# Attention-gated recurrent unit: history and targets in one transfer of 40 KB rows, two buffers in place of four

### What is the reference?

```python
aw = einsum('bti,hi->bth', targets, W_w) + W_b
att = softmax(sum(aw * history, -1, keepdims=True), axis=1)      # over the 200 steps
xu, xr, xg = (history @ w.T + b for the three input gates)

def step(h, xs):
    xu_t, xr_t, xg_t, a_t = xs
    u = sigmoid(xu_t + h @ hu_w.T + hu_b) * a_t
    r = sigmoid(xr_t + h @ hr_w.T + hr_b)
    g = tanh(xg_t + r * (h @ hg_w.T + hg_b))
    return (1.0 - u) * h + u * g
h = scan(step, zeros, steps 0..199)
out = concatenate([h, targets[:, 0]], -1) @ ln2_w.T + ln2_b
```

### Which lines change?

History and targets of ten steps lie side by side in HBM, so that a partition's row is 10 x 2 x 512 values (40 KB), and one transfer of 5.24 MB brings them into one of two buffers; the two take as much memory as the eight did. A buffer is refilled when all its ten units have been scored. The last chunk comes in three pieces (five, three and two steps). The separate copy of the first two steps' history is gone: ScalarE and GpSimd split it from the first chunk of each group, and the first buffer's refill waits for that. The opening of the recurrence stands two iterations (40 units) earlier. In the recurrence history comes into the history halves of the pair buffers, in rows of 2 KB.

```diff
-def bass_attention_gru(nc, hist, targ, targ0, x_open_hbm, w_att_in, w_all, out):
-    G, CH, H, _, N = hist.shape
-    T = CH * TC
+def bass_attention_gru(nc, pair, targ0, w_att_in, w_all, out):
+    G, CH, H, _, _, N = pair.shape
+    AC = 2 * TC
+    T = CH * AC
     KB = N // P
-    BUFS = 4
-    BODY = BUFS * TC
+    BUFS = 2
+    BODY = BUFS * AC
...
-    PIECES = ((0, 3), (3, TC))
+    HIST, TARG = 0, 1
+    TAILS = ((0, 5), (5, 8), (8, AC))
     EARLY = 2
+    OPEN = A_ITERS - 4
...
-        hist_buf = [sb(f"hist_buf{i}", [P, TC, N]) for i in range(BUFS)]
-        targ_buf = [sb(f"targ_buf{i}", [P, TC, KB, P]) for i in range(BUFS)]
+        pair_buf = [sb(f"pair_buf{i}", [P, AC, 2, N]) for i in range(BUFS)]
...
-        x_open = sb("x_open", [P, EARLY, G, N])
...
-            return hist_buf[2 * g + t // TC % 2][:, t % TC, :]
+            return pair_buf[g][:, t % AC, HIST, :]
...
-            def load_hist(b, g, c, q):
-                part = slice(*PIECES[q])
...
-            def refill(i, b, g):
-                for q, (_, end) in enumerate(PIECES):
-                    used = 2 * (g * T - BODY + b * TC + end)
-                    sp.wait_ge(a_v, i * (2 * BODY) + used)
-                    load_hist_at(b, g, i * BUFS + b, q)
-                    sp.wait_ge(a_dots, i * (2 * BODY) + (V_BANKS + used))
-                    load_targ_at(b, g, i * BUFS + b, q)
+            def load_pair(b, g, c):
+                sp.dma_start(pair_buf[b][:, :, :, :], pair[g, c, :, :, :, :]).then_inc(pair_in[b], DMA)
+
+            def load_pair_at(b, g, c):
+                sp.dma_start(pair_buf[b][:, :, :, :],
+                             pair[g, bass.ds(c, 1), :, :, :, :].rearrange("a p t w n -> p (a t) w n"))\
+                    .then_inc(pair_in[b], DMA)
+
+            def load_x(g, c):
+                part = slice(c * TC, (c + 1) * TC)
+                sp.dma_start(pair_buf[g][:, part, HIST, :], pair[g, 0, :, part, HIST, :]).then_inc(x_in[g][c], DMA)
+
+            def load_x_at(g, i, c):
+                part = slice(c * TC, (c + 1) * TC)
+                sp.dma_start(pair_buf[g][:, part, HIST, :],
+                             pair[g, bass.ds(i, 1), :, part, HIST, :].rearrange("a p t n -> p (a t) n"))\
+                    .then_inc(x_in[g][c], DMA)
+
+            def free(i, b, g):
+                if b == 0:
+                    sp.wait_ge(xl_done, EARLY * (g + 1))
+                sp.wait_ge(a_dots, i * (2 * BODY) + (2 * (g * T - BODY + (b + 1) * AC) + V_BANKS))
...
-                for q in range(len(PIECES)):
-                    load_hist(b, 0, b, q)
-                    load_targ(b, 0, b, q)
+                load_pair(b, 0, b)
             sp.dma_start(w_nat[:, :], w_all).then_inc(weights_in, DMA)
-            sp.dma_start(x_open[:, :, :, :], x_open_hbm).then_inc(x_open_in, DMA)
...
-                    refill(i, b, 0)
+                    free(i, b, 0)
+                    load_pair_at(b, 0, i * BUFS + b)
             for b in range(BUFS):
-                for q, (_, end) in enumerate(PIECES):
-                    sp.wait_ge(a_v, 2 * (T - BODY + b * TC + end))
-                    load_hist(b, 1, b, q)
-                    sp.wait_ge(a_dots, 2 * (T - BODY + b * TC + end) + V_BANKS)
-                    load_targ(b, 1, b, q)
-            with nc.Fori(1, A_ITERS, engines=(ENGINE.SP,), hint_back_edge=True) as i:
+                free(A_ITERS, b, 0)
+                load_pair(b, 1, b)
+            with nc.Fori(1, A_ITERS - 1, engines=(ENGINE.SP,), hint_back_edge=True) as i:
                 for b in range(BUFS):
-                    refill(i, b, 1)
+                    free(i, b, 1)
+                    load_pair_at(b, 1, i * BUFS + b)
+            for b in range(BUFS - 1):
+                free(A_ITERS - 1, b, 1)
+                load_pair(b, 1, CH - BUFS + b)
+            free(A_ITERS - 1, BUFS - 1, 1)
+            for (begin, end), landed in zip(TAILS, [pair_in[BUFS - 1]] + tail_in):
+                sp.dma_start(pair_buf[BUFS - 1][:, begin:end, :, :], pair[1, CH - 1, :, begin:end, :, :])\
+                    .then_inc(landed, DMA)
...
-            for b in (0, 2):
-                sp.wait_ge(a_v, 2 * (UNITS - BODY + (b + 1) * TC))
-                load_chunk(b, b // 2, b % 2)
+            for g in range(G):
+                sp.wait_ge(a_v, 2 * (UNITS - BODY + g * AC + TC))
+                load_x(g, 0)
...
-                        load_chunk_at(2 * g + c, g, i * 2 + c)
+                        load_x_at(g, i, c)
...
-            for j in range(EARLY * G):
-                split_low(j, j, x_open[:, j // G, j % G, :])
+            for g in range(G):
+                for t in range(EARLY):
+                    split_low(EARLY * g + t, t * G + g, pair_buf[0][:, t, HIST, :])
...
-                b = j // TC
-                for q, (begin, _) in enumerate(PIECES):
-                    if j % TC == begin:
-                        pe.wait_ge(hist_in[b][q], (i + (first // BODY + 1)) * DMA)
+                b = j // AC
+                if j % AC == 0:
+                    pe.wait_ge(pair_in[b], (i + (first // BODY + 1)) * DMA)
                 for h in range(2):
                     v = ring[2 * (j % 2) + h]
                     pe.wait_ge(a_dots, i * (2 * BODY) + (2 * (first + j) + h + 1))
                     for k in range(2):
                         last = nc.tensor.matmul(v[:, k * VC:k * VC + P + 1],
-                                                hist_buf[b][:, j % TC, (2 * h + k) * P:(2 * h + k + 1) * P],
+                                                pair_buf[b][:, j % AC, HIST, (2 * h + k) * P:(2 * h + k + 1) * P],
...
-            with nc.Fori(1, A_ITERS - 2, engines=(ENGINE.PE,), hint_back_edge=True) as i:
+            with nc.Fori(1, OPEN, engines=(ENGINE.PE,), hint_back_edge=True) as i:
...
-                unit_a(T, A_ITERS - 2, j, v_ring)
+                unit_a(T, OPEN, j, v_ring)
             pe.wait_ge(r_done, G)
             pe.wait_ge(u_done, G)
             for j in range(BODY):
                 if j == TC:
-                    pe.wait_ge(a_dots, 2 * (UNITS - BODY) + V_BANKS)
+                    pe.wait_ge(a_dots, 2 * (T + (OPEN + 1) * BODY) + V_BANKS)
                     mark_written(1)
                     candidate_of_history(0, 0)
                 if j == 2 * TC:
                     candidate_of_history(1, 1)
                     update_of_history(2, 2)
-                unit_a(T, A_ITERS - 1, j, v_last)
+                unit_a(T, OPEN + 1, j, v_last)
+            for j in range(BODY):
+                unit_a(T, OPEN + 2, j, v_last)
+            for j in range(BODY):
+                for q in range(2):
+                    if j == BODY - AC + TAILS[q + 1][0]:
+                        pe.wait_ge(tail_in[q], DMA)
+                unit_a(T, OPEN + 3, j, v_last)
...
+            def split_early(g):
+                act.wait_ge(pair_in[0], (g * A_ITERS + 1) * DMA)
+                for t in range(EARLY):
+                    nc.scalar.activation(x_hi[t * G + g][:, :], pair_buf[0][:, t, HIST, :], ACT.Copy).then_inc(xh_done, 1)
+
+            split_early(0)
...
-                            in1=targ_buf[b][:, j % TC, k, :], scale=1.0, scalar=v[:, m * VC + P:m * VC + P + 1],
+                            in1=pair_buf[b][:, j % AC, TARG, k * P:(k + 1) * P], scale=1.0, scalar=v[:, m * VC + P:m * VC + P + 1],
...
-        "in_hist": hist.reshape(GROUPS, N, T // TC, TC, P).transpose(0, 2, 4, 3, 1),
-        "in_targ": targ.reshape(GROUPS, N // P, P, T // TC, TC, P).transpose(0, 3, 2, 4, 1, 5),
+        "in_pair": np.stack([hist.reshape(GROUPS, N, T // AC, AC, P).transpose(0, 2, 4, 3, 1),
+                             targ.reshape(GROUPS, N // P, P, T // AC, AC, P).transpose(0, 3, 2, 4, 1, 5)
+                             .reshape(GROUPS, T // AC, P, AC, N)], axis=4),
         "in_targ0": targ[:, 0, :].reshape(GROUPS, N, P).transpose(2, 0, 1),
-        "in_x_open": hist[:, 0:2, :].reshape(GROUPS, N, 2, P).transpose(3, 2, 0, 1),
```

More of the change, by code:

```diff
@@ L110, in bass_attention_gru @@
         targ0_in = sem("targ0_in")
-        x_open_in = sem("x_open_in")
+        tail_in = [sem(f"tail_in{q}") for q in range(2)]
+        x_in = [[sem(f"x_in{g}{c}") for c in range(2)] for g in range(G)]
         w_hi_ready = sem("w_hi_ready")
@@ L114, in bass_attention_gru @@
         bias_ready = sem("bias_ready")
-        hist_in = [[sem(f"hist_in{b}{q}") for q in range(len(PIECES))] for b in range(BUFS)]
-        targ_in = [[sem(f"targ_in{b}{q}") for q in range(len(PIECES))] for b in range(BUFS)]
+        pair_in = [sem(f"pair_in{b}") for b in range(BUFS)]
         a_v = sem("a_v")
@@ L240, in _ @@
                 .then_inc(att_in[1][0], DMA)
-            for b in (1, 3):
-                sp.wait_ge(a_v, 2 * (UNITS - BODY + (b + 1) * TC))
-                load_chunk(b, b // 2, b % 2)
+            for g in range(G):
+                sp.wait_ge(a_v, 2 * (UNITS - BODY + (g + 1) * AC))
+                load_x(g, 1)
             for g in range(G):
```

(26 more changed lines are left out.)

### What does the profiler show before the change?

The page is one execution under the profiler, slowest core; times in us unless marked ns, Lnnn a source line. Parts: engine busy times, 40 slices in busy tenths (PEclk is TensorE's granted clock), DMA queues, the critical chain, the costliest instruction groups (busy, mean ns, idle before and its releaser), DMA issues.

```text
span 2207.9 us, 35354 instructions
## 1 busy us (share of the span) xinstructions
PE 2133.8 (97%) x10424; PEld 1756.6 (80%) x10424; DVE 1795.0 (81%) x5257; ACT 1231.3 (56%) x2023; POOL 1020.0 (46%) x805
## 2 busy tenths in 40 slices
PE   7888898898999999999999999999999999999999
PEld 7777787787888888888888888888888888888886
DVE  7889898888777777777777777777777777777777
ACT  0000000004777777777777777777777777777776
POOL 0000000002666666666666666666666666666665
PEclk9999999999999999999999999999999999999999
DMA  9999999998432332342342343333233234234220
GB/s 394 415 414 414 414 414 414 414 414 321 151 145 95 129 156 95 119 166 95 119 164 97 119 147 115 109 138 132 96 136 148 95 126 159 95 119 166 95 96 10
DMA packets 70471, 422.82 MB, mean 192 GB/s; under 512 B 7832, under 2 KB 7960, under 8 KB 49832
## 3 DMA queue, kind: packets, MB, share of 16 engines
q1 hardware_dynamic: 70440, 422.45, 49.5%
HBM read 421.07 MB, written 1.34 MB: 191 GB/s over the span
## 4 chain that ended last, share of the span: by engine, by line
PE 76%; DMA 18%; DVE 4%; SPq 1%; issue 1%; ACT 0%; POOL 0%; DVEq 0%
DMA targ_buf<-in_targ 17%; PE xg_ps L351 4%; PE u_ps L351 4%; PE r_ps L353 4%; PE r_ps L352 4%; PE u_ps L353 4%; PE r_ps L351 4%; PE u_ps L352 4%; PE xg_ps L353 4%; PE xg_ps L352 4%; PE hg_ps L357 4%; PE hg_ps L361 4%; PE u_ps L361 4%; PE hg_ps L358 4%; PE u_ps L357 4%; PE r_ps L361 4%
## 5 line engine op out<-in xcount | busy, mean ns | idle before, releaser
L273 POOL TENSOR_TENSOR x_lo<-hist_buf,x_hi 128x512 fp32r<-128x512 f32 x396 | 513.4, 1296 | 647.5 <-ACT x_hi L494 647.5
L282 POOL TENSOR_TENSOR ua<-u,att_bc 128x512 f32<-128x512 f32 x398 | 518.4, 1302 | 60.7 <-ACT u L507 55.8
L498 ACT ACTIVATE xg_ps<-xg_ps,w_nat 128x512 f32<-128x512 f32 x400 | 264.8, 662 | 391.5 <-PE xg_ps L353 391.5
L646 DVE SCALAR_TENSOR_TENSOR keep<-ua,h_ps 128x512 f32<-128x512 f32 x398 | 273.9, 688 | 229.3 <-POOL ua L282 229.3
L502 ACT ACTIVATE r<-r_ps,gate_bias 128x512 f32<-128x512 f32 x400 | 275.7, 689 | 201.6 <-PE r_ps L353 184.6
L666 DVE TENSOR_TENSOR h_lo<-h_ps,h_hi 128x512 fp32r<-128x512 f32 x398 | 275.3, 692 | 98.0 <-ACT h_hi L512 96.8
L507 ACT ACTIVATE u<-u_ps,gate_bias 128x512 f32<-128x512 f32 x400 | 275.8, 689 | 76.4 <-PE u_ps L361 76.4
L661 DVE SCALAR_TENSOR_TENSOR xg_ps<-hg_ps,w_nat,r 128x512 f32<-128x512 f32 x398 | 298.0, 749 | 0.5 <-PE hg_ps L361 0.5
L655 DVE TENSOR_TENSOR h_ps<-xg_ps,keep 128x512 f32<-128x512 f32 x396 | 276.9, 699 | 13.4
L322 PE MATMUL h_ps<-w_att,hist_buf 128*128 128x129 f32 x1560 | 239.6, 297 | 39.1 <-DVE s_dots L582 21.8
L651 DVE TENSOR_TENSOR xg_ps<-ua,xg_ps 128x512 f32<-128x512 f32 x398 | 274.3, 689 | 0.0
(11 more groups left out here) (93 smaller groups left out, 4047.4 us busy)
## 6 DMA issues: line engine op xcount, KB each, us to landing
hist_buf<-in_hist SPq DMA_DIRECT2D x80, 1280.0 KB, 8.8
att_bc<-att_dram SPq DMA_DIRECT2D x78, 1280.0 KB, 8.3
hist_buf<-in_hist SPq DMA_DIRECT2D x80, 768.0 KB, 18.6
targ_buf<-in_targ SPq DMA_DIRECT2D x80, 768.0 KB, 19.4
hist_buf<-in_hist SPq DMA_DIRECT2D x80, 512.0 KB, 19.5
targ_buf<-in_targ SPq DMA_DIRECT2D x80, 512.0 KB, 17.9
att_bc<-att_dram SPq DMA_DIRECT2D x2, 1024.0 KB, 4.6
x_open<-in_x_open SPq DMA_DIRECT2D x1, 1024.0 KB, 18.4
```

Of the source, the lines that this page charges most:

```text
L273: nc.gpsimd.tensor_tensor(x_lo[s % XB][:, :], x, x_hi[s % XB][:, :].bitcast(F32), ALU.subtract)\
L282: nc.gpsimd.tensor_tensor(ua_sb[g][:, :], u_sb[g][:, :], att_bc[g][c][:, t % TC, :], ALU.mult)\
```

### How fast was the old version?

| what | value |
|---|---|
| median of 3 runs | 2210.16 us (2209.27 to 2210.63) |
| profiled execution, its own time | 2209.67 us |
| its span in the profile | 2207.9 us |
| granted TensorE clock, mean | 0.998 |
| TensorE busy | 2133.8 us, 97% of the span |
| VectorE busy | 1795.0 us, 81% |
| HBM read | 421.07 MB |
| packets of all DMA queues | 70471 |
| history, pieces of 768 and 512 KB, issue to landing | 18.6 and 19.5 us |
| targets, pieces of 768 and 512 KB, issue to landing | 19.4 and 17.9 us |
| history, chunks of 1280 KB in the recurrence | 8.8 us |

### What did the forecast say?

The DMA queue was taken to bound scoring: start 2, first load 12.2, twenty cycles 518, less 8, gives 524 us; 14 us of inserted work makes 538 against 524. Predicted kernel time 2224 us, range 2196 to 2246 us.

### What happened to the run time?

Change in run time: +3.8%.

The changed kernel takes 2292.68 us (median of 4 runs, 2289.72 to 2295.6) against 2209.93 us of the kernel before: ratio 1.0375, 95% interval 1.0359 to 1.039. It is slower by 83 us, and the time lies above the range.

A forecast was written before the change was run, and what follows sets the result against it.

The forecast's parts named there:

- The transfer queue bounds the scoring stage, and longer rows raise its rate: Scoring stage: DMA queue bounds at 415 GB/s; 10 KB rows hold 430 GB/s, alone worth 17 us.
- A buffer's cycle is load, compute and restart, and the queue stands idle in each: Scoring stage: a cycle takes 25.9 us where two loads take 24.4, so the queue idles 1.5 us per cycle.
- Compute of 11.8 us: Scoring of one chunk: 11.3 us of VectorE plus about 0.5 us until its first product.
- Load and restart of 14.1 us: Buffer cycle in scoring: load 12.2 us, restart 1.9 us (1.75 from last score to transfer, 0.1 after landing).
- The end of the stage: twenty cycles less 8 us for the last chunk's three pieces: End of scoring: twenty cycles make 518 us, less 8 for the last chunk's pieces; stage ends at 524 us.
- The inserted work costs about 14 us, since nothing absorbs it: Scoring stage: opening gates 10 us, first group's softmax and transposes about 4 us; end moves to 538 us.
- The start: Beginning of scoring: start 2 us, then first load 12.2 us.
- All of it: Whole scoring stage: ends at 538 us against 524 us, 14 us later.
- The later stage takes its 2 KB rows without waiting: Stage after scoring: TensorE bounds it, so its 2 KB rows cause no waiting.
- The other side: Scoring stage: restart and compute overlap more, 430 GB/s holds, stage ends near 505 us, kernel 2191 us; faster by over 0.2%: 0.25.

### Why was the prediction wrong?

The prediction had the right direction and the right mechanism, and missed the size: 14 us of loss forecast, 83 measured. The main cause of the measured outcome is the grain of the handover. A buffer of ten steps is scored only when all ten have landed, and there are only two buffers, so load and compute of one buffer stand in a line instead of side by side: a cycle of 29.1 us for two chunks where two transfers back to back need some 24.2 us. Two runs show it from both sides. With the chunk landing in two halves (in rows of 20 KB in place of 40 KB), and nothing else of the change undone, the kernel took 2197.6 us. With the coarse waits alone put into the kernel before, on its rows of 4 and 6 KB, it took 2294.7 us, against 2292.7 us for the whole change.

Point by point:

- **The transfer queue bounds the scoring stage, and longer rows raise its rate.** Right of the kernel before and of the versions whose chunks land in halves; in the changed kernel the buffer's cycle bounds the stage. The rate was forecast at 430 GB/s from bursts of the later stage. A queue that never empties gave 415 GB/s before and 430 GB/s with 20 KB rows; a row of 40 KB takes one of the 16 DMA engines 1.514 us (median), which makes 433 GB/s. The 17 us that this was said to be worth alone came out when chunks landed in two halves: scoring ended at 507.7 us in place of 524.5. The Trainium skill, DMA: Bandwidth & Descriptors, "Why small descriptors are slow (HBM only)", puts a small fixed cost on each packet; the trace agrees in direction, 415 to 430 GB/s.
- **A buffer's cycle is load, compute and restart, and the queue stands idle in each.** Right in form. This is the step that failed in size: the cycle was put at 12.2 + 11.8 + 1.9 = 25.9 us and measured 29.1 us (29.4 and 28.7 in two successive cycles; 29.2 us on average of the 15 into which no other work falls). Nineteen cycles lie between the first matmul, at 16.8 us, and the last wait for a whole chunk, which ends at 579.15 us: 562.4 us in place of 492.1.
- **Compute of 11.8 us.** Mis-sized; from the first matmul to the last score it measured 13.7 us (14.1 and 13.4). The prediction took VectorE's busy time and let TensorE run at its full clock. But the waits that it forecast stop TensorE for 5.7 us in each cycle, and the granted clock after them was 0.50 for the first 5 to 6 us. The second buffer's ten units, which start without a wait in the same kernel, took 11.2 us (177.06 to 188.22). Ten units that start behind a wait but at full clock, in the version with idle matmuls, took 12.3 us from landing to the next issue, against 14.0 here. The Trainium skill, TensorE: Matmul & The Clock Gate, "HAM oscillation — how this bites in real kernels", tells of a loop whose wait for data makes every burst start on the slow clock; here the trace agrees, 0.50 at each of the 19 starts behind a wait of 4.3 to 6.6 us.
- **Load and restart of 14.1 us.** Low by 1.3, out of two errors that partly cancel. The transfer was put at 12.2 us by the rate of the stream alone and took 15.1 us from issue to landing; 5.24 MB at 433 GB/s are 12.1 us, so 3.0 us lie outside the stream. The Trainium skill, SBUF — State Buffer, "The DMA setup-cost knee", has a fit of 2 us plus the bytes at 436 GB/s, by which this transfer would take 14.0 us, an estimate; the measured 15.1 us decides. The restart was put at 1.75 us and took 0.2 us, and 0.1 us passed between landing and first matmul, as forecast. The 1.75 us had been read in the kernel before from a chain in which SyncE issues two other transfers first (L176 and L170, targets and history of other pieces). That chain, and the one of the changed kernel, whose last score ends at 176.90 us:

```profile
200.27 0.45 SPq L176
...
200.98 0.84 SPq L170
202.01 19.44 DMA targ_buf<-in_targ
```

```profile
176.80 0.10 DVE s_dots L582
...
177.06 15.10 DMA pair_buf<-in_pair
```

- **The end of the stage: twenty cycles less 8 us for the last chunk's three pieces.** Mis-sized. That leaves 17.9 us from the landing of the last but one chunk to the end; the two last chunks took 25.5 us (579.15 to 604.67), and at the prediction's own 11.3 us of VectorE a chunk they could not have taken less than 22.6.
- **The inserted work costs about 14 us, since nothing absorbs it.** Half of that can be seen. The cycle with the first group's softmax took 32.0 us and the two with the opening of the recurrence 31.6 and 31.2 us (between issues of the first buffer's transfers), 7.2 us together above 29.2. In the first two of them the transfer itself took 16.1 us, so not all of that is compute.
- **The start.** 14.2 us were forecast for the first chunk; TensorE began at 16.8 us, 2.6 us later.
- **All of it.** The end of scoring missed by 66.7 us (538 forecast, 604.7 measured): 63 us from nineteen cycles that were 3.3 us too short each, 7.6 from the end, 2.6 from the start, and 7 less for the inserted work.
- **The later stage takes its 2 KB rows without waiting.** Nearly. From the last maximum to the end it took 4.7 us longer (1688.1 against 1683.4). Three of them lie where the stages meet: from the maximum to the first matmul behind the broadcast in the chain (not the same one in both) went 18.7 us in place of 15.7, with the store of the attention at 3.54 in place of 2.43 us and its broadcast at 4.96 in place of 4.55 us. It came with something else than the coarse waits: with the chunk landing in two halves it was 1687.8 us as well, and with the coarse waits alone in the kernel before 1682.3 us. Whether the 2 KB rows or the moved opening make it was not tried. The chains from there, changed kernel first, then the kernel before:

```profile
604.67 1.00 DVE neg_max L603
...
610.68 3.54 DMA att_dram<-attT_lo
614.24 4.96 DMA att_bc<-att_dram
```

```profile
524.48 1.00 DVE neg_max L603
...
530.49 2.43 DMA att_dram<-attT_lo
532.93 4.55 DMA att_bc<-att_dram
```

- **The other side: the queue never empties and the kernel takes 2191 us.** It did not come with the change, but it names what the change would have brought with a finer handover: 2197.6 us.

How much of the loss hangs on the slow clock by itself stays open. Ten units took 14.0 us behind a wait and 12.3 us where they started at full clock; over nineteen cycles the difference would be 32 us, an estimate. With idle matmuls put behind 30 of the 40 chunks the clock rose from 0.88 to 0.98 (150 to 250 us), but the kernel gained only 8 us. Three things stood against it in that run: the clock still fell after six of 17 waits behind them, the idle matmuls themselves held up the next chunk in seven places, and where they were read (145 to 231 us) the transfers took 15.4 to 17.2 us in place of 15.1. Why they did stays open. Even at full clock the sum would leave a cycle of 15.1 + 12.3 = 27.4 us, an estimate, and so above the 24.2 us of two transfers.

### What carries over to other kernels?

With two buffers, add up one buffer's own round (issue, transfer, compute until the last reader) and compare it with two transfers; here the larger one was the time of two chunks. Long rows and large buffers can be had without that cost when the landing is told in pieces: two semaphores for the two halves of a chunk took the kernel from 2292.7 to 2197.6 us, and refilling in halves as well brought nothing more. Where a change brings waits to TensorE, size the work behind them with rows taken at half clock.

### What did the runs show of the hardware?

- A row of 20 KB in place of 4 and 6 KB raised the rate of a full queue from 415 to 430 GB/s; a row of 40 KB took one of the 16 DMA engines 1.514 us, which makes 433 GB/s.
- A single transfer of 5.24 MB took 15.1 us from issue to landing, 3.0 us more than its bytes at 433 GB/s; issued while another was still in flight, it took 16.1 to 16.4 us.
- After each of 19 waits of 4.3 to 6.6 us without a matmul TensorE ran at 0.50 of its clock (1.2 of 2.4 GHz), in the cycles read for 5 to 6 us. In the version with idle matmuls behind most chunks, 17 waits of 1.7 to 3.1 us behind them left the clock at 1.00 in 11 cases (after 2.80 us at 160 us) and lower in six (after 2.96 us at 190 us), so the length of the wait alone does not tell them apart.
